# Passes of 128, 128, 256, 256, 256 rows in a recommendation tower, with VectorE's turned blocks starting at the third pass

**Profile.** How to read it: one execution, slowest core, us unless ns; L and a number is a source line. 1 busy time by engine, 2 the same in 40 slices (tenths; PEclk the granted TensorE clock), 3 DMA queues, 4 the chain that set the end, 5 groups by cost and what they waited for, 6 DMA issues and landing times.

```text
span 427.9 us, 12416 instructions
## 1 busy us (share of the span) xinstructions
PE 402.8 (94%) x4612; PEld 280.7 (66%) x4612; DVE 307.5 (72%) x336; ACT 265.7 (62%) x1731; POOL 241.9 (57%) x260
## 2 busy tenths in 40 slices
PE   4588998969999999999999999999999999999997
PEld 3347888745767676767666767667667698974442
DVE  0125878666899999899999998899989878970000
ACT  1415689483597776575967765749587577761222
POOL 5777777777777777777777777777771000000000
PEclk9779999998999999999999999999999999999999
DMA  6897111123343333444333443333343200000000
GB/s 191 294 333 271 30 28 31 30 49 62 77 82 75 75 79 80 78 88 85 76 73 78 86 80 76 77 79 78 76 78 61 52 19 2 3 2 2 0 0 0
DMA packets 74110, 32.48 MB, mean 76 GB/s; under 512 B 59745, under 2 KB 67761, under 8 KB 74050
## 3 DMA queue, kind: packets, MB, share of 16 engines
q1 hardware_dynamic: 65314, 22.24, 20.7%
q0 software_dynamic: 8192, 8.40, 10.3%
q10 hardware_dynamic: 544, 1.05, 0.7%
HBM read 25.37 MB, written 6.30 MB: 74 GB/s over the span
## 4 chain that ended last, share of the span: by engine, by line
PE 69%; ACT 9%; issue 7%; DVE 7%; DMA 4%; POOL 3%; SPq 0%; DVEq 0%; ACTq 0%
PE t_ps L526 30%; PE acc L545 19%; PE t_ps L580 10%; PE t_ps L520 7%; ACT bprod L750 6%; DVE prod L658 5%; DMA gathered<-tbl_dram,idx 2%; ACT mixed L699 2%; POOL gathered L471 2%; PE tp L495 1%; PE tp L490 1%; DVE turned L680 1%; POOL xb L471 1%; DVE bprod L643 1%; ACT xt L699 1%
## 5 line engine op out<-in xcount | busy, mean ns | idle before, releaser
L658 DVE TENSOR_TENSOR prod<-t_ps,xt 128x1024 f32<-128x1024 f32 (+1 forms) x202 | 217.5, 1114 | 56.2 <-PE t_ps L526 51.3
L471 POOL DMA_INDIRECT gathered<-tbl_dram,idx x224 | 211.4, 944 | 68.3 <-issue 66.4
L526 PE MATMUL t_ps<-xt,kres 64*128 64x256 f32 (+1 forms) x2000 | 204.0, 347 | 11.3 <-ACT xt L699 4.6
L750 ACT ACTIVATE bprod<-bprod 128x64 f32<-128x64 f32 x768 | 183.9, 242 | 27.6 <-DVE bprod L643 25.0
L526 PEld LDWEIGHTS t_ps<-xt,kres 64*128 64x128 f32 x2000 | 159.2, 189 | 54.2 <-issue 22.8
L750 ACT ACTIVATION_READ_ACCUMULATOR bprod<-bprod 128x1 f32 x768 | 144.2, 188 | 0.0
L545 PE MATMUL acc<-prod,sel 128*32 128x256 f32 (+1 forms) x2000 | 99.3, 343 | 0.0
L545 PEld LDWEIGHTS acc<-prod,sel 128*32 128x32 f32 x2000 | 56.6, 110 | 36.6 <-issue 14.4
L643 DVE TENSOR_TENSOR bprod<-t_ps,xb 128x1024 f32<-128x1024 f32 x48 | 57.4, 1211 | 9.0 <-PE t_ps L520 5.2
L699 ACT ACTIVATE mixed<-xt 64x256 f32<-64x256 f32 (+2 forms) x140 | 55.2, 395 | 1.5
L520 PE MATMUL t_ps<-kres,xt 64*128 64x256 f32 x384 | 48.8, 383 | 0.7 <-ACT xt L699 0.5
(11 more groups left out here) (26 smaller groups left out, 56.1 us busy)
## 6 DMA issues: line engine op xcount, KB each, us to landing
kres<-kres_dram SPq DMA_DIRECT2D x9, 768.0 KB, 5.9
squares_dram<-turned SPq DMA_DIRECT2D x160, 32.0 KB
xt<-squares_dram SPq DMA_DIRECT2D x40, 128.0 KB
gathered<-tbl_dram,idx POOLq DMA_INDIRECT x224
squares_dram<-turned SPq DMA_DIRECT2D x64, 16.0 KB
xt<-squares_dram SPq DMA_DIRECT2D x16, 64.0 KB
pij<-w_pair_dram ACTq DMA_DIRECT2D x1, 512.0 KB, 4.2
pij<-w_dram ACTq DMA_DIRECT2D x1, 512.0 KB, 5.2
```

The lines of the kernel that those rows point to most:

```text
L471: pool.indirect_dma_start(out=block_tile(b)[:, t, DIM * half:DIM * (half + 1)], out_offset=None, in_=tables[f], in_offset=bass.IndirectOff ...
L526: mm = pe.matmul(t_ps[:, i % TBUFS, h, s * rows:(s + 1) * rows], kres[64 * h:64 * h + 64, (first + s) * P:(first + s + 1) * P], xt[64 * h: ...
L658: last = nc.vector.tensor_tensor(to[:, :, s:s + at, :], t[:, :, s:s + at, :], factors(i, s, at), ALU.mult)
L750: last = nc.scalar.activation(x, x, ACT.Copy, accum_out=b_sums[:, p % 2, t, row:row + 1])
```

**Timings so far.**

- time, median of 3 runs: 429.95 us (429.74 to 430.0)
- time of the profiled execution: 429.69 us
- its span: 427.9 us
- mean granted TensorE clock: 0.984
- TensorE (PE) busy: 402.8 us, 94%
- VectorE (DVE) busy: 307.5 us, 72%
- ScalarE (ACT) busy: 265.7 us, 62%
- GpSimd (POOL) busy: 241.9 us, 57%

**Reference program.**

```python
e = jnp.stack([tbl_f[ids[:, f]] for f in range(32)], axis=1)      # 1024 x 32 x 64
rows, cols = np.triu_indices(32, k=1)                             # 496 pairs
p = e[:, rows, :]
q = e[:, cols, :]
pij = jnp.einsum('bpe,dpe,bpd->bp', p, kernel, q)
z = pij @ W.T + b                                                 # 1024 x 256
h = jnp.concatenate([z, dense_ctx], axis=1)                       # 1024 x 272
h = jnp.maximum(h @ W_top1 + b_top1, 0.0)                         # 512
h = jnp.maximum(h @ W_top2 + b_top2, 0.0)                         # 256
y = h @ W_top3
```

**Patch.** The passes become 128, 128, 256, 256 and 256 rows. All 32 blocks of the first two passes are transposed by TensorE, and VectorE turns all blocks of the last three. `xt` holds 512 rows in place of 640: the fourth pass goes where the first two were, the fifth where the third was, and each waits for the last product of the pass it writes over. The look-ahead with which a turn must be placed in VectorE's order falls from 6 macros to 3 (`TBUFS`). The order in which SyncE issues the moves and the place of the mixes are adapted.

```diff
-PASS_ROWS = (128, 256, 256, 256, 128)
+PASS_ROWS = (128, 128, 256, 256, 256)
...
-XT_AT = (0, 128, 384, 0, 256)
-XT_AFTER = (None, None, None, 1, 1)
-XT_ROWS = 640
+XT_AT = (0, 128, 256, 0, 256)
+XT_AFTER = (None, None, None, 1, 2)
+XT_ROWS = 512
...
-TURNED = BLOCKS + 8
+TURNED = 2 * BLOCKS
...
     for i in range(NM):
-        ahead = needs(min(i + 6, NM - 1))
+        ahead = needs(min(i + TBUFS, NM - 1))
         while turn < NB and (turn <= ahead or (lands[turn] + 1 <= dve and not turns.get(i))):
...
-    at = max(first - (4 if p else 1), PLACE[p * BLOCKS + 4 * w + 3], MIX_USES[n - 2][3] + 1 if n > 1 else 0)
+    at = max(first - (4 if p else 1), min(first, PLACE[p * BLOCKS + 4 * w + 3]), MIX_USES[n - 2][3] + 1 if n > 1 else 0, max(MIX_AT, default=0))
...
             for b in range(TURNED, NB):
                 move_out(b)
-                behind = int(tiles_in(b) == 1)
-                if b - behind >= TURNED and tiles_in(b - behind) == tiles_in(b):
-                    move_in(b - behind)
+                if tiles_in(b) > 1:
+                    move_in(b)
+                else:
+                    if b > TURNED and tiles_in(b - 1) == 1:
+                        move_in(b - 1)
+                    if b == NB - 1 or tiles_in(b + 1) > 1:
+                        move_in(b)
                 if b % BLOCKS == 0 and b // BLOCKS >= 2:
                     load_dense(b // BLOCKS - 2)
-            move_in(NB - 1)
```

**After the run.** The edit cost 3.2% of the run time.

The changed kernel takes 444.41 us (median of 4 runs, 440.11 to 445.81) beside 429.88 us of the kernel before; the ratio is 1.0321, with a 95% interval of 1.025 to 1.0392. It is slower by 14.5 us. The profiled execution took 445.81 us, with a span of 444.0 us and a mean granted clock of 0.969 (before 0.984).

The account below looks back on a forecast made before the run. TensorE was taken to bound the kernel; 429.95 us, less 7.8 us of second-pass waits and lowered clock, plus 1.5 us of new third-pass waits, gave 423.6 us, range 420.5 to 427.5.

Parts of the forecast that it names:

- TensorE bounds the kernel: Whole kernel outside the start: TensorE is busy for nearly the whole span, except in the second pass.
- the waits of the second pass go: Second pass, 60 to 110 us: TensorE's idle time and the lowered clock's cost vanish, 7.8 us in all.
- The second pass ends near 121 us: Second pass: 31 macros at 0.98 + 0.49 us and some 12 transposes, from 74 us, end near 121 us.
- The third pass gets its blocks just in time: Third pass: ninth block arrives at about 137 us, wanted near 138 us; 1.5 us of new waits kept.
- forty gathers: Third pass: the ninth block comes forty gathers' time, 40 us, after the old one.
- The trip as a chain: Way through VectorE and DRAM: a block is in xt 9.2 us after its gather was issued.
- The way to slower: Third pass: VectorE stands for unlanded blocks, eight stands of 1.2 us, lowered clock; about 432 us; slower 0.05.

**Why the prediction was wrong.**

It forecast 423.6 us (420.5 to 427.5) and a faster kernel; 444.41 us was measured.

- **TensorE bounds the kernel, and the waits of the second pass go, 7.8 us.** Right in kind, too large in size. From 80 to 110 us TensorE's idle time fell from 4.2 us to 0.3 us and the granted clock rose from 0.94 to 1.00. But the 1.8 us of idle time from 60 to 80 us, counted in, stayed (2.1 us), so some 5.4 us went.
- **The second pass ends near 121 us.** Right: the last macro of 128-row steps ended at 119.5 us, with 1.47 us a macro as read from the old trace.
- **The third pass gets its blocks just in time, with 1.5 us of new waits.** This step failed and carries the result. TensorE waited 15.5 us for `xt` there, and the clock, at 0.89 and 0.91 in the two windows that hold the pass, took another 8.7 us. The sum looked at the ninth block alone, and reckoned that a block is turned when it has landed and needs 9.2 us from the issue of its last gather, so that this one would be in `xt` near 137 us and wanted near 138 us. (Its "forty gathers" are 32; at 1.25 us these give the 40 us that it used.) But a turn has a fixed place in VectorE's order, and the place was too late. The first block of the pass was turned at 99.8 us, 8 us after it had landed near 91.5 us; the seventh, turned at 135.7 us, stood behind a multiply that waited 3.77 us for TensorE, and was used 7.9 us later. The ninth left GpSimd at 128.8 us, was turned only at 148.2 us and used at 155.2 us, after a wait of 4.16 us; the third, fourth, fifth, seventh and eighth were waited for too.
- **What made the places late.** The order is fixed at build time by a small time model, `event_places`, and its clock was 7.8 us behind the kernel when it placed the first turn of the third pass: it ends the multiply before it at 92.1 us, and in the trace this ended at 99.9 us. Of these, 4.9 us are there after six macros, from the start of the kernel, and most of the rest comes in two steps, at the 20th and the 34th macro. A price of a 128-row macro that is 0.18 us too low, times 46 macros (8.3 us), would meet the sum only by chance: from the 36th to the 46th macro the clock loses 0.1 us. In the kernel before there was nothing to lose, as VectorE stood 4.18 us for the gather ahead of its first turn anyway. A price raised from 1.29 to 1.47 us makes up for the lag: with it and a look-ahead of 9 both clocks stood at 92.2 us after 41 macros, the turn came 6.7 us earlier, and the kernel took 430.3 us; with a look-ahead of 9 alone it took 438.6 us. The look-ahead, cut from 6 macros to 3, is the smaller part: put back alone it gave 438.7 us, and in the old kernel the cut alone cost 3.5 us. The diff showed it, and the prediction gave it no term. The higher price with a look-ahead of 3 was not run, so the shares hold in this order only.
- **The trip as a chain.** The prediction priced it once; but SyncE carries one block after another, waiting for each to land in DRAM, at 4.3 to 5.7 us a block in the kernel with look-ahead 9 (once the dense loads behind the first are done), so a late first turn makes the blocks behind it late. With four waits for a landing taken out of SyncE's way the kernel took 433.4 us in place of 438.6 us. The Trainium skill (SBUF — State Buffer, "The DMA setup-cost knee") says that a transfer pays about 2 us whatever its size. By that, as an estimate, the two moves of a block take at least 4 us; the trace agrees, with 1.96 to 2.2 us from the issue of a move in to its landing (4.03 us in one case) and 1.96 to 3.5 us for the last move out.
- **The way to slower.** The prediction feared that VectorE would stand for blocks that had not landed. In the slow kernel it never did. The opposite held: landed blocks waited in line. The Trainium skill (PSUM — Partial Sum Buffer, "Engine vs sequencer instructions") says that VectorE's queue is strictly first in, first out; the trace agrees, as no turn passed a waiting multiply.

So the main cause: blocks of the third pass, up to the ninth, reached `xt` late, because their turns stood too late in VectorE's order and SyncE's chain of moves began too late: TensorE waited 15.5 us for them, and its clock fell. Moving turns earlier, with the same passes, brought 444.4 us down to 430.3 us. Each beside its own kernel before (429.9 and 428.5 us), the loss fell from 14.5 us to 1.8 us, the ratio from 1.0321 to 1.0031. TensorE in VectorE's place for the pass's first eight blocks gave 429.2 us beside 428.5 us, so the passes and the ring themselves do not cost the 14.5 us.

Why the time won in the second pass is not then a gain: with the turns placed early TensorE still waited 6.1 us from 120 to 140 us. Of this, 3.3 us were for VectorE, which had stood 4.9 us for the gathers of the seventh and eighth block, and 2.7 us were for the eighth block in `xt`, which SyncE took 4.9 us after its turn began, as it was still at the seventh. It isn't shown that the gathers, one in 1.25 us, must cost the first part: with a look-ahead of 9 these turns stood ahead of the landing of their blocks, and with one of 6 and the low price VectorE stood for no gather. The higher price with a look-ahead of 6, or with SyncE's waits for landings taken out, was not run. Whether a better order would leave a gain is open.

**What to carry to other kernels.**

A kernel whose order is fixed at build time by a small time model changes its order when tile sizes change: set the model's clock beside the trace, from the start of the kernel on, before judging the change. When work moves to a path with a fixed place in an engine's order, price it from its place and from the queue behind it, not from when its data lands; and a landing waited for in the issuing engine delays the moves behind it. Waits taken from one pass are a gain only if the next pass's data is there in time. And a sum that meets a measured delay is not yet its cause: compare the two clocks at more than one point.

**What the runs showed of the hardware that was not expected.**

In the changed kernel the spread between executions goes with the granted clock. It took 440.11 us at a mean clock of 0.981 and 445.81 us at 0.969; 0.012 of 444 us is 5.3 us, of a difference of 5.7 us. The kernel with the higher price took 428.52 us at 0.992 and 432.87 us at 0.984. In the kernel before the two go together less closely (428.46 us at 0.984, 429.98 us at 0.988), and its 30 executions stayed within 428.0 and 430.0 us.

The clock does not fall at once behind every wait. These are the windows from 110 to 140 us, first of the changed kernel with a look-ahead of 9 macros and then of the one that has the higher price in its time model too (busy time of PE, PEld, DVE, ACT, POOL; then PEclk, DMA share, GB/s):

```profile
110.00:140.00 30.00, 23.93 (x364) 18.96 (x362) 21.59 (x25) 19.81 (x132) 22.69 (x24) 0.94 0.42 81
110.00:140.00 30.00, 23.46 (x368) 18.12 (x367) 21.91 (x24) 20.51 (x134) 22.65 (x24) 1.00 0.40 79
```

TensorE's 6.1 us of idle time came with a mean of 0.94 in the first, 6.5 us with 1.00, the full 2.4 GHz, in the second. There the clock fell only behind the last of its waits, which ended at 139.27 us (0.92 from 140 to 160 us, beside 0.91 in the other). What tells the two apart was not tried.
